# An attention and expert-routing block on one core: one scattered row for all eight choices, weights in the final sum, and another engine order

**Profile.** How to read it: one execution, slowest core, us unless ns; L and a number is a source line. 1 busy time by engine, 2 the same in 40 slices (tenths; PEclk the granted TensorE clock), 3 DMA queues, 4 the chain that set the end, 5 groups by cost and what they waited for, 6 DMA issues and landing times.

```text
span 1386.1 us, 25845 instructions
## 1 busy us (share of the span) xinstructions
PE 1049.3 (76%) x6957; PEld 827.1 (60%) x6958; DVE 538.2 (39%) x2076; ACT 510.0 (37%) x1474; POOL 585.9 (42%) x678
## 2 busy tenths in 40 slices
PE   5777777778867776765587887877888887887477
PEld 4655555556655555553366676666676676666365
DVE  2534444445444444445333323323323223331454
ACT  4544444444444444443033333333333232333000
POOL 0243344344434434436254545555555555546000
PEclk9867666666666766776699989999979889986788
DMA  4423343323112111112354444444445423442897
GB/s 127 133 78 110 120 131 118 110 77 106 66 57 70 58 51 63 55 44 84 107 150 145 143 132 147 145 138 142 149 137 145 136 69 84 137 143 81 365 421 315
DMA packets 98657, 176.43 MB, mean 127 GB/s; under 512 B 18496, under 2 KB 75200, under 8 KB 92992
## 3 DMA queue, kind: packets, MB, share of 16 engines
q1 hardware_dynamic: 66368, 100.48, 23.8%
q0 software_dynamic: 27648, 71.36, 14.4%
q10 hardware_dynamic: 4608, 4.20, 0.9%
HBM read 95.03 MB, written 85.37 MB: 130 GB/s over the span
## 4 chain that ended last, share of the span: by engine, by line
PE 37%; another core or an unknown queue 23%; DVE 12%; issue 10%; ACT 7%; DMA 6%; POOL 1%; SPq 1%; ACTq 1%; DVEq 1%; POOLq 0%
PE ps L610 12%; PE ps L634 8%; DMA WGU<-results 5%; PE ps L623 3%; PE ps L415 3%; PE ps L433 3%; DVE junk L1045 2%; PE ps L596 2%; PE ps L496 2%; ACT H L830 2%; ACT H L775 1%; PE ps L652 1%; DVE SM L947 1%; DVE small L941 1%
## 5 line engine op out<-in xcount | busy, mean ns | idle before, releaser
L892 POOL DMA_INDIRECT results<-H,attnT x320 | 315.0, 985 | 299.1 <-issue 268.7
L873 POOL DMA_INDIRECT dispatch<-H,small x256 | 249.6, 975 | 142.7 <-issue 72.8
L610 PE MATMUL ps<-WGU,PT 128*128 x1280 | 198.6, 319 | 80.1 <-DVE SM L1142 80.1
L610 PEld LDWEIGHTS ps<-WGU,PT 128*128 128x128 f32 x1280 | 183.5, 228 | 95.8 <-issue 95.8
L634 PE MATMUL ps<-WD,SM 64*128 x640 | 172.8, 413 | 1.4 <-ACT H L830 1.4
L818 ACT COPY SM<-ps 64x256 f32<-64x256 f32 x160 | 58.2, 364 | 308.7 <-remote 168.0
L1120 DVE COPY PT<-ps 128x512 f32<-128x512 f32 x160 | 110.1, 688 | 152.4 <-PE ps L610 98.3
L1142 DVE TENSOR_TENSOR SM<-SM,ps 128x128 f32<-128x128 f32 x160 | 46.0, 288 | 268.3 <-ACT SM L811 144.0
L634 PEld LDWEIGHTS ps<-WD,SM 64*128 64x128 f32 x640 | 122.0, 201 | 36.9 <-issue 20.2
L830 ACT ACTIVATE H<-ps,attnT 128x256 f32<-128x256 f32 x320 | 133.3, 469 | 3.2 <-PE ps L634 3.2
L596 PE MATMUL ps<-ident,wide 128*128 128x128 f32 x640 | 94.0, 293 | 36.5 <-DVE PT L1120 13.6
(11 more groups left out here) (160 smaller groups left out, 1492.2 us busy)
## 6 DMA issues: line engine op xcount, KB each, us to landing
wide<-dispatch SPq DMA_DIRECT2D x320, 129.0 KB
WGU<-results SPq DMA_DIRECT2D x32, 1024.0 KB, 17.6
WGU<-in_wgu_dram SPq DMA_DIRECT2D x8, 1024.0 KB
dispatch<-padding SPq DMA_DIRECT2D x41, 129.0 KB
results<-H,attnT POOLq DMA_INDIRECT x320
X<-in_x_dram SPq DMA_DIRECT2D x32, 128.0 KB, 2.1
WD<-in_wd_dram SPq DMA_DIRECT2D x8, 512.0 KB
dispatch<-H,small POOLq DMA_INDIRECT x256
```

The costliest lines, as they stand in the source:

```text
L610: n = pe.matmul(ps[:, 2 + v, t * 2 * I:(t + 1) * 2 * I], xTs[:, v, t, kc, :], WGU[:, e, kc, :], start=(kc == 0), stop=(kc == KC - 1))
L873: pool.indirect_dma_start(dispatch, bass.IndirectOffsetOnAxis(posi[:, s, k:k + 1], 0), h2x[:, s, k, :], None).then_inc(dispatched[s], 16)
L892: pool.indirect_dma_start(results, bass.IndirectOffsetOnAxis(result_at[:, u, t:t + 1], 0), eo[:, u % NP, t, :], None, bounds_check=TOKENS ...
```

**Old kernel.**

| what | value |
|---|---|
| time, median of 3 | 1386.76 us (1386.4 to 1387.56) |
| profiled execution | 1387.97 us, span 1386.1 us |
| busy in the span | TensorE 1049.3 us, VectorE 538.2 us, ScalarE 510.0 us, GpSimd 585.9 us |
| mean granted TensorE clock | 0.79 |
| VectorE add of 128x256 in stage 3 (L1161) | 426 ns |
| VectorE chain of adds of an even block (L1155, L1157, L1159, L1161) | 1220 + 692 + 425 + 426 ns |
| last scatter into `dispatch` ends | about 669 us |
| stage 2's first matmuls start | about 680 us |

**Task.**

```python
x = x + xattn(layernorm(x), ctx)      # 16 heads of 16, causal, keys/values from a 64-wide context
x = x + ffn(layernorm(x))
# ffn: h [4096, 256]
shared = silu(h @ sg.T) * (h @ su.T) @ sd.T;  shared = sigmoid(h @ seg.T) * shared
probs = softmax(h @ router_w.T)                 # 64 experts
top_vals, top_idx = top_k(probs, 8);  top_vals /= sum(top_vals)
out[t] = shared[t] + sum_k top_vals[t,k] * (silu(g) * u) @ wd[e].T,   g, u = split(h[t] @ wgu[e].T),  e = top_idx[t,k]
```

**Change tried.**

- In stage 1 a row is scattered as it is to its eight places: 256 values, the token's first result place, and the list of its eight experts (one byte each), 1034 bytes as 16-bit units instead of 1032 bytes. The seven copies of the row, the eight masked reductions that found the places, and the per-block weights go; the places come from one masked multiply and a `max`. There are four row buffers instead of two.
- Router and shared expert are done one block later, the scatter too; the loops of all engines have their parts in a new order, and 36 steps instead of 35.
- The top values and indices of all blocks are kept, and the weights are computed for all blocks at once, between stage 1 and stage 2 and at the end of stage 2.
- In stage 2 VectorE finds a row's place in `results` by counting the listed experts below the tile's own (three small operations in place of two copies), and ScalarE copies a pair of results in one operation without a weight.
- In stage 3 VectorE multiplies and adds eight times for an even block, and for an odd block TensorE multiplies by eight diagonal matrices of weights, which ScalarE makes.

```diff
-            def step(i, s):                      # PE
+            def step(i, n):
                 transpose_xh(i)
+                transpose_h2(i - 3, (n + 1) % NR)
                 transpose_attn(i - 2)
-                project_k(i, s)
+                project_k(i, n % 2)
                 project_q(i)
+                shared_and_router(i - 3)
+                project_out(i - 2)
+                transpose_hs(i - 4)
+                transpose_p(i - 1)
+                shared_down(i - 4)
+                scores(i)
+                times_v(i - 1)
                 prefix(i - 3)
-                transpose_hs(i - 3)
-                project_out(i - 2)
-                transpose_p(i - 1)
-                shared_down(i - 3)
-                scores(i)
-                transpose_h2(i - 2, s)
-                times_v(i - 1)
-                shared_and_router(i - 2)
-                project_v(i, s)
+                project_v(i, n % 2)
...
-            def repeat_h2(i, s):
-                    act.copy(h2x[:, s, 1:TOPK, 0:D],
-                             h2x[:, s, 0:1, 0:D].broadcast_to([P, TOPK - 1, D])).then_inc(h2c_ready, 1)
...
-            def step(i, s):                      # ACT
-                gates(i - 3)
+            def step(i, n):
                 copy_xhT(i)
+                copy_h2T(i - 3)
+                copy_attnT(i - 2)
                 exponentials(i - 1)
                 copy_k(i)
-                choice_weights(i - 3)
+                gates(i - 3)
+                copy_q(i)
                 copy_v(i - 1)
-                copy_attnT(i - 2)
-                copy_hsT(i - 3)
-                copy_q(i)
+                copy_hsT(i - 4)
                 copy_p(i - 1)
+                keep_top(i - 3)
                 rstd_2(i - 2)
-                normalise_1(i + 1, 1 - s)
-                rstd_1(i + 2, s)
-                copy_h2T(i - 2)
-                repeat_h2(i - 2, s)
+                normalise_1(i + 1, (n + 1) % 2)
+                rstd_1(i + 2, n % 2)
...
-                    for t in range(2):
-                        n = act.activation(eo[:, u % NP, t, :], ps[:, 6 + u % 2, t * D:(t + 1) * D], ACT.Copy,
-                                           scale=row_weight[:, u, t:t + 1])
-                    n.then_inc(eo_ready, 1)
+                    act.copy(eo[:, u % NP, :, :],
+                             ps[:, 6 + u % 2, :].rearrange("p (t c) -> p t c", t=2)).then_inc(eo_ready, 1)
...
+                for k in range(TOPK):            # ACT, make_diagonal, once for two blocks
+                    t = act.activation(diagonal[v][:, k, :], ident[:, :], ACT.Copy,
+                                       scale=weight[:, j * 2 + 1, k:k + 1])
...
                     for k in range(TOPK):        # POOL, scatter_rows
-                        pool.indirect_dma_start(dispatch, bass.IndirectOffsetOnAxis(posi[:, s, k:k + 1], 0),
-                                                h2x[:, s, k, :], None).then_inc(dispatched[s], 16)
+                        pool.indirect_dma_start(dispatch, bass.IndirectOffsetOnAxis(posi[:, r, k:k + 1], 0),
+                                                rows16[:, r, 0:HALVES], None).then_inc(dispatched[r], 16)
...
-                    for k in range(TOPK):        # DVE, place
-                        t = dve.scalar_tensor_tensor(junk[:, k, :], expertno[:, :], idxf[:, k:k + 1], pose, ALU.is_equal,
-                                                     ALU.mult, accum_out=posf[:, k:k + 1])
-                    t.then_inc(posf_ready, 1)
+                    dve.scalar_tensor_tensor(mpose, rep, REMOVED, pose, ALU.is_equal, ALU.mult).then_inc(mpose_ready, 1)
+                    dve.max(posf, mpose).then_inc(posf_ready, 1)
+                    dve.tensor_copy(posi[:, r, :], posf).then_inc(pos_ready, 1)
...
-            def step(i, s):                      # DVE
-                shared_hidden(i - 3)
-                route(i - 3)
-                place(i - 3, 1 - s)
+            def step(i, n):
+                place(i - 4, n)
+                route(i - 3, (n + 1) % NR)
                 add_attention(i - 2)
                 stats_2(i - 2)
-                weigh(i - 3, 1 - s)
-                stats_1(i + 2, s)
-                normalise_2(i - 2, s)
+                shared_hidden(i - 3)
+                stats_1(i + 2, n % 2)
+                add_shared(i - 4)
+                normalise_2(i - 2, (n + 2) % NR)
                 row_max(i)
                 subtract_max(i)
                 divide(i - 1)
-                add_shared(i - 3)
...
+                    dve.tensor_tensor(lower, xt8[:, u % NP, :, LIST:LIST + TOPK],   # compare_experts
+                                      etabP[:, bass.ds(m * 2, 2)].unsqueeze(2).broadcast_to([P, 2, TOPK]),
+                                      ALU.is_lt).then_inc(lower_ready, 1)
+                    dve.tensor_reduce(rank, lower, AX.X, ALU.add).then_inc(rank_ready, 1)   # count_lower
+                    dve.tensor_tensor(result_at[:, u, :], rank, xt16[:, u % NP, :, TOKEN],  # find_results
+                                      ALU.add).then_inc(tags_ready, 1)
...
             def pair_step(m, u):                 # DVE, stage 2
+                compare_experts(m, u)
                 copy_rowsT(m, u)
-                copy_tags(m, u)
+                count_lower(m, u)
                 hidden(m - 2, (u - 2) % NU)
+                find_results(m, u)
...
-                dve.tensor_tensor(res[:, u, 0:4, :], res[:, u, 0:4, :], res[:, u, 4:8, :], ALU.add).then_inc(four_left, 1)
...
+                for k in range(TOPK):            # DVE, finish_even
+                    t = dve.scalar_tensor_tensor(X[:, j * 2 + u, :], res[:, u, k, :], weight[:, j * 2 + u, k:k + 1],
+                                                 X[:, j * 2 + u, :], ALU.mult, ALU.add)
```

More of the change, by code:

```diff
@@ L20 @@
 U32 = mybir.dt.uint32
+U16 = mybir.dt.uint16
+U8 = mybir.dt.uint8
 ALU = mybir.AluOpType
@@ L38 @@
 W8 = I + 1 + I + E
-ROW = D + 2
+ROWP = D + 3
+HALVES = 2 * D + 5
+LIST = 4 * D
+TOKEN = 2 * D + 4
+NR = 4
 HB = NB // 2
@@ L52 @@
 NS = 8
-NOWHERE = 1 << 20
+NOWHERE = (1 << 16) - 1
 LN_EXP_SET = 6
@@ L97, in build @@
         regionrow = sb("regionrow", [P, E])
-        places = sb("places", [P, TOPK], I32)
-        junk = sb("junk", [P, TOPK, E], BF16)
+        places = sb("places", [P, 1], I32)
+        candidates = sb("candidates", [E, P], BF16)[:, :]
+        tops = sb("tops", [P, NB, TOPK])
+        choice_sum = sb("choice_sum", [P, NB])
+        weight = sb("weight", [P, NB, TOPK])
+        ranks = sb("ranks", [P, NB, TOPK])
+        etabP = sb("etabP", [P, TILES])
+        ecolumn = sb("ecolumn", [E, P])
         maskb = sb("maskb", [P, E], BF16)
         msum = sb("msum", [P, E], BF16)
-        small = sb("small", [P, 408])
+        small = sb("small", [P, 456])
         used = [0]
@@ L189, in build @@
         pv_ps = ps[:, 5, 0:HP * PVW].rearrange("p (h c) -> p h c", h=HP)
-        PT_ps = [ps[:, b, :].rearrange("p (j t) -> p j t", j=4) for b in (5, 7)]
+        PT_ps = [ps[:, b, :].rearrange("p (j t) -> p j t", j=4) for b in (5, 4)]
         pre_ps = ps[:, 6, 0:E]
@@ L218, in build @@
                 "an_ready attnT_made attnT_ready wo_made x1_ready stats2_done var2_ready ln2_done rstd2_ready "
[L219 to L225, removed]
+                "h2_ready h2T_made h2T_ready g8_made top_ready rep_ready mask_ready idx_ready "
+                "list_ready token_ready top_kept mpose_ready eg_ready egl_ready egs_ready hsg_ready hs_ready pre_made "
+                "hsT_made hsT_ready sd_made resid_ready pose_ready posf_ready pos_ready msum_ready").split())
+        dispatched = [sem(f"dispatched{s}") for s in range(NR)]
+        counts_made, tab_step, tab_ready, ends_made, rows_made, tileno_ready, share_step, choice_exp = (
+            sem(n) for n in
+            "counts_made tab_step tab_ready ends_made rows_made tileno_ready share_step choice_exp".split())
         padding_ready, pads_in, may_spill, spill_step, windows_step, windows_ready = (
@@ L242, in steps @@
         def steps(eng, step):
[L245 to L251, removed]
+            for i in range(6):
+                step(i, i % NR)
+            with eng.Fori(6, NB - 2 - (NR - 1), NR) as i:
+                for u in range(NR):
+                    step(i + u, (6 + u) % NR)
+            for i in range(NB - 2, NB + 4):
+                step(i, i % NR)
         passed = {}
@@ L368, in load_pair @@
                     r = sp.snap(rows_of[t], min_val=0, max_val=SPILL + (SPILLS - 1) * P)
-                    sp.dma_start(xt[:, s, t, :], dispatch[bass.ds(r, P), :]).then_inc(xt_in[s], 16)
+                    sp.dma_start(xt16[:, s, t, 0:HALVES], dispatch[bass.ds(r, P), :]).then_inc(xt_in[s], 16)
             sp.wait_ge(pads_in, 16 * (GAPS + SPILLS))
-            for s in range(2):
-                sp.wait_ge(dispatched[s], NB // 2 * 16 * TOPK)
+            for s in range(NR):
+                sp.wait_ge(dispatched[s], NB // NR * 16 * TOPK)
```

(93 more changed lines are left out.)

162 lines of the change are left out of this document (81 added, 81 removed).

**Forecast.** It took hand-over waits between in-order engines, with no engine full, to bound stage 1, TensorE's wait for the hidden product stage 2, and DMA (92% busy) stage 3: 1387 - 66 - 3 - 36 + 2 = 1284 us, range 1215 to 1365.

**After the run.** The edit saved 5.5% of the run time.

The kernel after takes 1311.57 us (median of 8 runs, 1308.94 to 1315.91) beside 1386.63 us on the same chip: ratio 0.945, 95% interval 0.9427 to 0.9473, so 5.5% faster. It lies inside the range, 28 us above the predicted 1284 us.

The account below looks back on a forecast made before the run.

Parts of the forecast that it names:

- TensorE waits for ScalarE's input copy and for VectorE's division: Stage 1: TensorE idles 2.5 us of a 20 us step at two hand-overs; 2 us return over some 33 steps, 66 us.
- the transition: Passage from stage 1 to stage 2: about 3 us gained, since places and rows are ready sooner.
- The change takes 1.69 us of row copies off ScalarE and 1.7 us of reductions off VectorE in each step.: Stage 1: work removed from two engines in each step, counted towards the 66 us.
- One plain copy saves about 0.35 us a pair: Stage 2: one copy replaces two weighted ones of 469 ns; 0.45 us for each of 80 quads, 36 us.
- The three small VectorE operations and the later release of the row buffers might delay TensorE.: Stage 2, part of the slower case: third operation some 0.2 us for 160 pairs; ending near 1410 us, chance of slower 0.09.
- Stage 3 costs 2 us more.: Stage 3: DMA engines 92% busy, so VectorE's eight multiply-adds cost only some 2 us at the end.
- A steadier TensorE may be granted a higher clock.: TensorE: a granted clock above 0.66 would take more time off; no size given, outside the sum.

**Why the total came near and its reasons did not hold.**

The main cause of the gain: stage 1 became 72.9 us shorter, of about 80 us in the traces, because the loop that runs once a block, from GpSimd's eight scatters back to the next eight, became shorter, from 19.5 to 17.1 us a block. Two parts of the change made it so. The new order, together with the rest of the change but with ScalarE's row copies and VectorE's eight masked reductions put back, had 0.9675 of the time of before. Taking the reductions out gives the rest, but only in the new order: with them put back alone the kernel took 1378.96 beside 1335.06 us on one chip (0.968 and 0.9385 of before).

- **"TensorE waits for ScalarE's input copy and for VectorE's division, and the new order brings 2 of those 2.5 us a step back, 66 us."** Stage 1 and the transition gained 72.9 us beside the 69 us forecast for both. That the size came near is luck, as these waits were not the cause. In the kernel before they are the places where a later hold becomes visible:

```profile
425.44 0.96 POOL L873 DMA_INDIRECT dispatch<-H,small  x1 [0.30 <-issue]
...
427.95 0.37 ACT L686 COPY wide<-ps 128x256 f32<-128x256 f32 x1 [2.77 <-remote]
...
428.37 1.86 PE L433 MATMUL ps<-wide,WQ 128*128 128x128 f32 x7 [2.76 <-ACT wide L686]
```

  The last scatter of a block starts at 425.44 us, and the input copy, released by TensorE, starts 2.51 us later, the query projection behind it. This distance is 2.5 to 2.6 us in every second step, 3.3 to 3.6 us in the others, and TensorE waits for the copy in every second step only. With the input copy put ahead of the gates, and nothing else changed, that wait fell from 22.1 to 4.0 us in 360 us of stage 1 and the kernel became 1.2% slower (1439.55 us, interval 0.6 to 1.8%), while the wait for the division rose from 20.7 to 25.9 us. What the change did: the scatters no longer wait for weights that stood behind the attention's addition, and the time from a block's last scatter start to the next block's first fell from 10.3 and 12.7 us in turn to 8.4 to 9.6 us in most steps. With the reductions back it is 10.7 us.
- **"The change takes 1.69 us of row copies off ScalarE and 1.7 us of reductions off VectorE in each step."** True as busy time, and worth nothing by itself: both taken off in the old order gave 1436.74 us, 1.0% slower than before. There most of the reductions' time passed while VectorE would have waited for TensorE's output projection anyway (such waits rose from 4.7 to 14.9 us when the work was gone). In the new order they stand between the division and the cast that releases the scatters, and there they cost 43.9 us; ScalarE's copies cost 0.4 us, which is within the spread. One operation of the same 1.7 us in the reductions' place cost about as much (0.9726 of before, interval 0.9659 to 0.9793), so their time counts and not their number.
- **"One plain copy saves about 0.35 us a pair; 0.45 us for two pairs, 36 us in stage 2."** This term failed: stage 2 gained 6.2 us in the two first traces, and 17.5 to 22 us on a slower chip, where kernels with the stage 2 of before took 630.0 and 634.5 us for it and one with the stage 2 of after 612.5 us. That the copy stands in the chain was right, the size was not. A pair's copying went from 0.83 us (two instructions that overlap, and not twice 469 ns) to 0.58 us, 0.25 us less. With two copies put back into the kernel after, two pairs took 7.85 in place of 7.59 us and the kernel 16 to 18 us more. So of the two pairs' copies only one counts, as it seems: the rest of the chain (output matmul, the gate's SiLU, the hidden product, the next gate and up matmuls) hides the other. Why the first two traces show less, 7.37 and 7.26 us on the mean for two pairs, the runs do not explain.
- **"The three small VectorE operations and the later release of the row buffers might delay TensorE."** They did not turn the result: stage 2 became shorter, and with VectorE's row copy moved ahead of the three operations the kernel had 0.9407 beside 0.9385 of before, within the intervals. The release of the buffers was not varied.
- **"Stage 3 costs 2 us more."** It took 101.7 beside 102.5 us with the DMA engines 93% busy; the eight multiply-adds took 484 ns each, and no more time shows for them or for the diagonals.
- **"A steadier TensorE may be granted a higher clock."** Hardly: 0.68 for 0.66 in stage 1.

What stays open is how the scatters hold TensorE. That they do is read from these points. When time was added ahead of them, up to TensorE's scores nothing but the scatters moved, and its next product then moved by as much. In 26 of the 28 steps of the kernel after that have scatters and scores, this product starts 2.9 to 3.7 us after the last scatter's start; in the two others one scatter came some 1.6 us late, and it is 2.3 and 1.2 us, so the distance is no fixed rule. And the first steps have no scatters yet. Here is the fourth of them in the kernel after, from scores to scores, and a later step. The columns are the stretch, the busy us (x instructions) of TensorE, its weight loads, VectorE, ScalarE and GpSimd, then the granted clock, the DMA share and GB/s:

```profile
35.97:46.46 10.49, 9.20 (x115) 7.71 (x114) 6.01 (x19) 7.06 (x23) 0.00 (x0) 1.00 0.42 109
...
435.20:452.58 17.38, 15.49 (x120) 12.72 (x119) 7.85 (x26) 7.86 (x25) 7.61 (x8) 0.71 0.21 70
```

With nearly the same matmuls the one takes 10.49 us and the other 17.38 us. In the first the scores take 0.72 us without a pause; with scatters they take 2.7 to 4.5 us. A part of the difference is the granted clock, 1.00 beside 0.71, and no run took out the scatters alone, made fewer of them, or put the cast ahead of the added work. Nor did a run separate what else came with the new order: the four row buffers, and the weights moved out of stage 1.

**What to carry to other kernels.**

When several in-order engines share a loop and none is full, look for the chain that closes on itself, by fixed distances between starts that repeat in every step, before pricing the idle time at the instruction where it shows. Removing work pays only where it stands in that chain: the same 1.7 us was worth nothing in one order and 3% in the other, so a test of a part of such a change must be made in both orders. Where two pairs overlap, what is saved on each pair's copy may count once for both, as the one copy runs while its neighbour is waited for. And look at the first steps of a pipeline: a step in which one kind of work has not begun is an experiment that the trace already holds.

**What the runs showed of the hardware.**

**Scatters from GpSimd and TensorE.** In the kernel after, TensorE runs on while a block's first indirect DMAs are issued, then pauses, most often for about 1.2 us at a time, with no releaser in the profile, and goes on with its next product 2.9 to 3.7 us after the last one's start in most steps. The pauses are not tied to one kind of matmul: in the kernel before, in the step whose scatters begin at 68.48 us, they stand in the product with the values (0.95 and 1.01 us among them), and its scores, which come before the second scatter, take 0.72 us without one. One scatter takes 0.96 us and they follow at 1.27 us.

The Trainium skill, page "Perfetto Trace Analysis", section "Summary: the profiler window per engine type", says that a matmul's end is estimated and that a DMA issued by GpSimd shows the making of its descriptors, not the data's way. The trace agrees with the first: in the kernel after, VectorE's addition of the shared expert's output waits for a matmul whose record ends at 383.26 us, and starts at 386.32 us, after 1.60 us in which VectorE was idle. Starts and releases of the other engines are the safer marks here.

**The granted clock follows the step.** In stage 1 it is full (1.00, 2.4 GHz) once a step and half (0.50, 1.2 GHz) for the rest. With the reductions back (the same columns; TensorE's busy time stands behind the length of the stretch, the granted clock third from the end):

```profile
392.00:394.00 2.00, 1.98 (x13) 1.40 (x12) 1.72 (x9) 1.94 (x8) 1.39 (x3) 0.95 0.19 66
394.00:396.00 2.00, 1.59 (x31) 0.80 (x31) 1.22 (x5) 0.01 (x2) 1.66 (x2) 1.00 0.37 132
396.00:398.00 2.00, 0.27 (x1) 0.23 (x2) 0.00 (x0) 1.95 (x7) 0.96 (x1) 1.00 0.31 110
398.00:400.00 2.00, 1.15 (x10) 0.80 (x10) 1.05 (x3) 0.59 (x3) 0.00 (x0) 0.75 0.07 23
400.00:402.00 2.00, 2.00 (x26) 2.00 (x24) 1.87 (x2) 0.00 (x0) 0.00 (x0) 0.50 0.00 0
```

TensorE had worked without a gap before the clock rose, and was busy for only 0.27 of 2 us before it fell. The work behind the pause then runs at half the clock. The Trainium skill, page "TensorE: Matmul & The Clock Gate", section "Part 1: The HAM clock gate", says that the gate goes by how busy TensorE has lately been; these rows agree with it. Whether a shorter pause would also save clock, no run here separates; the clock's first fall in the kernel after's loop, between 50 and 52 us (0.60 on the mean), comes before the first scatter at 53.16 us.
